# Making the second projection's normalized input pieces chunk by chunk inside its loop

## What was changed

Ahead of the loop only the pieces of the first chunk are made. The loop over the chunks is written out (the counter is a constant of the program instead of a register) on VectorE, ScalarE and TensorE. In its turn for one chunk, ScalarE normalizes the next chunk at the beginning, and the two halves of that chunk are transposed before the second bank of the third tile (TensorE), with high pieces at that place on ScalarE and low pieces one bank later on VectorE. They use the two banks of `rot_ps`; TensorE waits for the low pieces of the preceding rotated tiles before it, and for the new low pieces before its next transpose of a rotated tile. The class's methods are divided into one call per half without another change. The hunks of the class are cut to the new functions.

```diff
+    def make_high(self, act, n):
+        c, h, bank, n = self.halves()[n]
+        act.wait_ge(self.turned, n + 1)
+        act.activation(self.xT[:, 0, h, c * CHUNK:(c + 1) * CHUNK], self.turned_ps[:, bank, :], ACT.Copy) \
+           .then_inc(self.high, 1)
...
+    def open(self, dve):
         self.stats.scale(dve)
         dve.sem_inc(self.low, 2)
...
+    def apply(self, dve, c):
+        k = self.k
+        for t in range(c * CT, (c + 1) * CT):
+            ins = dve.tensor_scalar(self.xn[:, t, :], k.x[:, t, :], k.rstd[:, t:t + 1], k.shift[:, t:t + 1],
+                                    ALU.mult, ALU.add)
+        ins.then_inc(self.xn_ready, 1)
+
+    def make_low(self, dve, n):
+        c, h, bank, n = self.halves()[n]
+        at = slice(c * CHUNK, (c + 1) * CHUNK)
+        dve.wait_ge(self.high, n + 1)
+        dve.tensor_tensor(self.xT[:, 1, h, at], self.turned_ps[:, bank, :], self.xT[:, 0, h, at],
+                          ALU.subtract).then_inc(self.low, 1)
...
+    def turn_half(self, pe, n):
+
+        c, h, bank, n = self.halves()[n]
+        pe.wait_ge(self.xn_ready, c + 1)
+        pe.wait_ge(self.low, n + 1)
+        for j in range(CT):
+            ins = pe.transpose(self.turned_ps[:, bank, j * P:(j + 1) * P],
+                               self.xn[:, c * CT + j, h * P:(h + 1) * P], self.k.ident[:, :])
+        ins.then_inc(self.turned, 1)
...
         PT = PART // P
         NR = PT * ROT
+
+        TURNED = NR
+        NEXT = NR + PT
...
             dve.sem_inc(qk_low, 2)
-            nd.norm(dve)
+            nd.open(dve)
+            dve.sem_inc(applied, 1)
+            nd.apply(dve, 0)
+            for n in range(KD):
+                nd.make_low(dve, n)
             dve.wait_ge(loaded, 32)
-            with dve.Fori(0, PARTS // 2) as i:
-                for bank, rotated in steps():
+            for i in range(PARTS // 2):
+                for at, (bank, rotated) in enumerate(steps()):
+                    if at == NEXT + 2 and i + 1 < CHUNKS:
+                        for h in range(KD):
+                            nd.make_low(dve, (i + 1) * KD + h)
...
-            nd.make_pieces(act)
-            with act.Fori(0, PARTS // 2) as i:
-                for bank, rotated in steps():
+            nd.stats.root(act)
+            for h in range(KD):
+                nd.make_high(act, h)
+            act.wait_ge(applied, 1)
+            for i in range(PARTS // 2):
+                if i + 1 < CHUNKS:
+                    for t in range((i + 1) * CT, (i + 2) * CT):
+                        ins = act.activation(nd.xn[:, t, :], k.x[:, t, :], ACT.Identity, scale=k.rstd[:, t:t + 1],
+                                             bias=k.shift[:, t:t + 1])
+                    ins.then_inc(nd.xn_ready, 1)
+                for at, (bank, rotated) in enumerate(steps()):
+                    if at == NEXT + 1 and i + 1 < CHUNKS:
+                        for h in range(KD):
+                            nd.make_high(act, (i + 1) * KD + h)
...
-            nd.turn(pe)
-            with pe.Fori(0, PARTS // 2) as i:
-                for bank, rotated in steps():
+            for h in range(KD):
+                nd.turn_half(pe, h)
+            for i in range(PARTS // 2):
+                pe.wait_ge(nd.low, 2 + (i + 1) * KD)
+                for at, (bank, rotated) in enumerate(steps()):
+                    if at == NEXT + 1 and i + 1 < CHUNKS:
+                        for h in range(KD):
+                            pe.wait_ge(qk_low, i * (2 * NR) + TURNED + h + 1)
+                            nd.turn_half(pe, (i + 1) * KD + h)
+                    if at > NEXT and i + 1 < CHUNKS and rotated is not None:
+                        pe.wait_ge(nd.low, 2 + (i + 2) * KD)
```

More of the change, by code:

```diff
@@ L235, in norm @@
-    def norm(self, dve):
-        k = self.k
+        for n in range(CHUNKS * KD):
+            self.make_high(act, n)
+    def open(self, dve):
         self.stats.scale(dve)
         dve.sem_inc(self.low, 2)
[L241 to L247, removed]
+    def apply(self, dve, c):
[4 more added lines that the diff above has]
+        ins.then_inc(self.xn_ready, 1)
@@ L248, in norm @@
+    def make_low(self, dve, n):
[4 more added lines that the diff above has]
+                          ALU.subtract).then_inc(self.low, 1)
+    def norm(self, dve):
+        self.open(dve)
+        self.apply(dve, 0)
         for c, h, bank, n in self.halves():
             if h == 0 and c + 1 < CHUNKS:
-                apply(c + 1)
@@ L251, in norm @@
[L251 to L254, removed]
-    def turn(self, pe):
[L258 to L264, removed]
+                self.apply(dve, c + 1)
@@ new lines, in norm @@
+            self.make_low(dve, n)
+    def turn_half(self, pe, n):
[6 more added lines that the diff above has]
+        ins.then_inc(self.turned, 1)
+    def turn(self, pe):
+        for n in range(CHUNKS * KD):
+            self.turn_half(pe, n)
@@ L1358, in qkv1 @@
         scaled = m.sem("scaled")
+        applied = m.sem("applied")
         rot_ready = m.sem("rot_ready")
```

## The computation

```python
def _layernorm(x, axis=-1, eps=1e-05):
    m = jnp.mean(x, axis=axis, keepdims=True)
    v = jnp.var(x, axis=axis, keepdims=True)
    return (x - m) / jnp.sqrt(v + eps)
...
    xqkv = x @ Wqkv                       # x: 2048 x 256, Wqkv: 256 x 3072
    xq = xqkv[..., :q_size].reshape(B, S, N_HEADS, HEAD_DIM)
    xk = xqkv[..., q_size:q_size + kv_size].reshape(B, S, N_KV_HEADS, HEAD_DIM)
    xv = xqkv[..., q_size + kv_size:].reshape(B, S, N_KV_HEADS, HEAD_DIM)
    xq = apply_rotary_emb(xq)
    xk = apply_rotary_emb(xk)
```

## Where the time went without the edit

| what | before |
|---|---|
| time, median of 3 runs | 2160.73 us (2154.51 to 2162.7) |
| the profiled execution: time, span | 2151.99 us, 2150.3 us |
| pieces of all chunks made, 780 to 797 us: PE, DVE, ACT busy | 7.79, 13.07, 6.37 us of 17 |
| second turn of the loop, 843 to 888 us: PE, DVE, ACT, POOL busy | 42.13, 39.91, 13.10, 27.69 us of 45 |
| granted TensorE clock in these two stretches | 0.52, 1.00 |

### One profiled run, no edit

How to read it: one execution, slowest core, us unless ns; L and a number is a source line. 1 busy time by engine, 2 the same in 40 slices (tenths; PEclk the granted TensorE clock), 3 DMA queues, 4 the chain that set the end, 5 groups by cost and what they waited for, 6 DMA issues and landing times. The chain is left out here.

```text
span 2150.3 us, 44112 instructions
## 1 busy us (share of the span) xinstructions
PE 1942.1 (90%) x16576; PEld 1192.0 (55%) x16576; DVE 1655.9 (77%) x3616; ACT 1150.7 (54%) x1706; POOL 1022.8 (48%) x919
## 2 busy tenths in 40 slices
PE   4699999998689969995999999999999999988998
PEld 3432223334555544442577777777777777777565
DVE  6589879985665668885999999999999999513565
ACT  3425877786335323322567777777777777700332
POOL 0000110012005416662788888888888888900222
PEclk8669989999869989997999999999999999999899
DMA  1260000000020014454343243334222232251000
GB/s 52 62 127 1 1 1 1 2 2 9 7 99 1 1 20 123 137 151 147 69 121 80 80 119 80 80 80 120 80 80 80 80 80 60 70 228 77 1 20 20
DMA packets 166275, 142.36 MB, mean 66 GB/s; under 512 B 81133, under 2 KB 142461, under 8 KB 160705
## 3 DMA queue, kind: packets, MB, share of 16 engines
q1 hardware_dynamic: 165728, 139.21, 23.1%
q10 hardware_dynamic: 352, 0.53, 0.1%
HBM read 76.09 MB, written 46.56 MB: 57 GB/s over the span
## 5 line engine op out<-in xcount | busy, mean ns | idle before, releaser
L1777 POOL TENSOR_TENSOR attn_low<-attn_prob,attn_high 128x1024 f16<-128x1024 f32 (+2 forms) x448 | 604.0, 1369 | 123.2 <-ACT attn_prob L1891 122.8
L1891 ACT ACTIVATE attn_high<-attn_shift 128x1024 f16<-128x1024 f32 (+2 forms) x448 | 320.3, 715 | 258.7 <-DVE attn_shift L1845 205.6
L1942 PE MATMUL attn_o_ps<-attn_v,attn_high 128*128 128x129 f16 x2176 | 387.9, 219 | 2.1 <-POOL attn_low L1777 2.1
L1943 PE MATMUL attn_o_ps<-attn_v,attn_high 128*128 128x128 f16 x2176 | 387.9, 220 | 0.0
L1944 PE MATMUL attn_o_ps<-attn_v,attn_low 128*128 128x129 f16 x2176 | 386.8, 218 | 0.0
L876 DVE TENSOR_REDUCE attn_part<-attn_ring_ps 128x1 f32<-128x512 f32 (+3 forms) x576 | 340.8, 653 | 46.1 <-PE attn_ring_ps L955 25.4
L942 ACT ACTIVATE attn_prob<-attn_score_ps 128x1024 f32<-128x1024 f32 (+3 forms) x320 | 268.8, 899 | 105.4 <-PE attn_score_ps L1003 104.4
L1845 DVE TENSOR_TENSOR attn_shift<-attn_score_ps,attn_row 128x1024 f32<-128x1024 f32 (+3 forms) x384 | 308.6, 817 | 17.9 <-PE attn_score_ps L1922 17.2
L1891 ACT ACTIVATE attn_prob<-attn_shift 128x1024 f32<-128x1024 f32 (+2 forms) x448 | 315.9, 705 | 0.0
L1805 DVE TENSOR_REDUCE attn_part<-attn_max_ps 128x1 f32<-128x512 f32 x384 | 261.8, 684 | 43.5 <-PE attn_max_ps L1906 40.1
L1197 POOL TENSOR_TENSOR f_hid_pieces<-f_hid,f_hid_pieces 128x512 f16<-128x512 f32 x72 | 83.2, 1158 | 385.4 <-ACT f_hid_pieces L1278 384.9
(11 more groups left out here) (215 smaller groups left out, 3112.7 us busy)
## 6 DMA issues: line engine op xcount, KB each, us to landing
qk_scr<-qkv_qk SPq DMA_DIRECT2D x80, 256.0 KB
attT_scr<-attn_attT SPq DMA_DIRECT2D x64, 256.0 KB, 2.3
attn_row<-row_scr SPq DMA_DIRECT2D x62, 256.0 KB, 3.3
attn_q<-qk_scr SPq DMA_DIRECT2D x15, 1024.0 KB, 5.0
wo_attT<-attT_scr SPq DMA_DIRECT2D x15, 1024.0 KB, 10.5
v_scr<-qkv_v SPq DMA_DIRECT2D x16, 258.0 KB, 3.6
attn_v<-v_scr SPq DMA_DIRECT2D x4, 1032.0 KB, 8.4
row_scr<-attn_mxT SPq DMA_DIRECT2D x248, 0.5 KB
```

What stands on the lines that cost most here:

```text
L1777: ins = pool.tensor_tensor(low[:, u % plan.RING, s, off:CHUNK], prob[:, u % 2, s, off:CHUNK], high[:, u % plan.RING, s, off:CHUNK], ALU.su ...
L1891: ins = act.activation(out, shift[:, u % 2, s, off:CHUNK], ACT.Exp, scale=SCALE)
L1942: pe.matmul(o_ps[:, t, 0:VO], ph, vh, start=start, stop=False, skip_group_check=True)
L1943: pe.matmul(o_ps[:, t, 0:D1], ph, vl, start=False, stop=False, skip_group_check=True)
```

## A guess before measuring

VectorE was taken to set the loop's pace, TensorE close behind. Terms of -7.9 (start), +10 (insertions) and -5 (registers) gave about -3 us, put at -5 for possible overlap: 2155 us, range 2145 to 2165.

## Measured

New time over old: 1.0051, so slower.

The changed kernel takes 2168.81 us (median of 6 runs, 2167.59 to 2171.08) against 2159.39 us before (6 runs beside it, 2154.51 to 2162.7): a ratio of 1.0051, 95% interval 1.0038 to 1.0063, so 0.5% slower. The profiled executions differ by more (spans of 2165.9 and 2150.3 us), but 5.2 us of that lie ahead of the stage, in code that the change leaves alone (the norm's first instruction stands at 786.26 against 781.02).

What follows compares the result with a forecast made beforehand.

Steps and rivals of the forecast that it cites:

- The start: Ahead of the loop: the first product need wait for only two pieces, not all eight, starting near 789.2; 7.9 us saved.
- The insertion: In three turns: VectorE stands 2.0 us behind the second transposed half, plus 1.38 for new low pieces; 3.4 us a chunk.
- an overlap that it did not work out: In the loop: the standing still may partly overlap with VectorE's lag, so the sum went from about -3 to -5 us.
- The registers: In the loop: writing it out removes register arithmetic, 0.35 us by 16 tiles, about 5 us saved.
- each tile's worst gap: On VectorE in the loop: the 0.31 us before a product shrinks by 0.1 us once the loop is written out.
- five other gaps: In each tile of the loop: each shrinks by 0.05 us once the loop is written out.
- Off the path: On ScalarE in the loop: the next chunk's normalization falls into its idle time; no cost was put on it.
- The way to slower: In the loop: registers cost nothing and 3.4 us grow to 5 by the new low pieces' wait; +7 us, 2168 us; slower 0.07.

## Review

### Why the prediction was wrong

The main cause of the 0.5% slowdown is that TensorE, in each of the three turns that make the next chunk's pieces, waits twice with products of the loop standing behind the wait: once for the last rotated tile's low piece, ahead of the second transposed half, and once for the two new low pieces. VectorE, which sets the pace, then stands still for these products: 18.7 us in the changed loop, 4.8 in the loop before. With both waits moved behind the products (the two halves together with the first wait), and the same work, it stood 3.1 us, the kernel took 2153.2 us instead of 2168.8, and the loop 183.7 us instead of 200.3.

- **The start.** Forecast: 7.9 us saved, because the first product needs only two of eight pieces. Measured: 8.1 us (16.1 to 8.0 us from the norm's first instruction to the first product). Right; 0.3 us of it came also with nothing but the loops written out.
- **The insertion: the step that failed.** Forecast: 3.4 us a chunk, 2.0 of VectorE standing behind the second half's wait and 1.38 of new low pieces. Both terms were there, with 2.04 and 1.29 us in the second turn. What was missed is the second wait: the sum put it at nothing, as the forecast took the wait for the new low pieces to stand ahead of the next transpose, but the program has it ahead of the whole step, and so ahead of a product that doesn't need it. In the second turn TensorE stood 2.82 us there and VectorE 1.99. With this wait alone moved behind the product, each turn got 2.9 us shorter and the kernel took 2158.8 us. The turns grew by 5.6 to 6.8 us each, not by 3.4. The forecast also took 2 us off its sum for an overlap that it did not work out; in the second turn the parts add up to 6.1 us and the turn grew by 5.6, so little of them overlapped.
- **The clock.** No term of the forecast had it. In the second and third turns the granted clock was 0.88 over the 14 us around the insertion, in the first 0.76. In the second, the products behind the stop took 1.89 and 2.35 us instead of 1.46. With the wait for the new low pieces moved, it was 1.00 around the second and third turns' insertions, and with both waits moved around all three. So this is a part of what the waits cost: an estimate for the second turn is 1.2 us, from VectorE's 0.76 us of standing and the 0.43 us by which the first slow product was longer; it wasn't tried apart from the waits. The Trainium skill, "TensorE: Matmul & The Clock Gate", Part 1, says that for this engine "the default state is throttled, and activity releases the throttle"; the trace agrees, with single matmuls starting 0.43 us apart at the start of the loop and again behind the stop, and 0.22 us apart after further work.
- **The registers: a term of the wrong size.** Forecast: 5 us from writing out the loop. With only that done, the loop took 2.1 us less. The 0.1 us for each tile's worst gap was right (0.31 to 0.22 us); the 0.05 for each of five other gaps was nothing. By the program VectorE waits there for its own two products; that this is why they don't move was not tried. The 0.31 us at each change of turns was not in the forecast.
- **Off the path.** Normalizing on ScalarE left no cost that can be told, as forecast: with both waits moved, the three turns with an insertion took 3.2 us more than those of the written-out loop without insertions, less than the three times 1.29 us of the new low pieces on VectorE.
- **The way to slower** was named at 2168 us, with 5 us a chunk and no gain from registers. That the time came out there is partly luck: the insertions cost 20.1 us instead of 15, and the registers gave 2.1 instead of nothing. Its place was nearly right, but it was priced as a little more of the first wait, when it was a wait of its own.

The sum closes by the traces: -8.1 for the start, -2.1 for the written-out loops, +16.6 for the two waits (200.27 less 183.72), and +3.6 for what is left without them (183.72 less 180.16). Of these 3.6, 3.2 lie in the three turns with an insertion and 0.4 in the fourth, for a reason that stays open. That is +10 us in the stage, 9.4 in the medians. The forecast's sum was -3 us; of the 13 us between, the insertions make 10 and the registers 3.

### What to carry to other kernels

When work is put into a loop on an engine that runs in program order, read what stands behind each of its waits, not only what the wait is for: a wait belongs directly ahead of the instruction that needs it, and independent products belong ahead of the wait. Here two moved waits were worth 15.6 us, about twice the 8.1 us that the overlap itself had to give. Price each wait by the engine that sets the pace, and count a stop of TensorE as possibly two costs, the standing and a slower clock after it.

### What the runs showed that was not expected

The clock fell after stops as short as these. In the first turn it fell after a stop of 1.38 us:

```profile
820.96 0.72 PE L272 MATMUL qkv_rot_ps<-ident,qkv_xn 128*128 128x128 f32 x4 [1.38 <-DVE qkv_qk L1476]
...
821.48 2.77 PE L1548 MATMUL qkv_qkv_ps<-a_wqkv,qkv_xT 128*128 128x512 f16 x6
```

In this timeline of the changed kernel the product took 2.77 us; in the second turn the stop of 1.38 us at the same place was followed by a product of 1.46 us, and the clock fell only after the later stop of 2.82. With only the wait for the new low pieces moved, the clock fell in the first turn too, behind the same stop of 1.38 us (granted clock 0.88 over 14 us); with both moved, TensorE's longest stop there was 0.68 us, and the clock stayed at 1.00 in all three turns. The same stop can thus cost differently from turn to turn. Why it did so here is open.
